# A decoder's cross-attention on one core: stacked keys loaded by pairs of heads, context split in place, one reciprocal a batch, maxima in PSUM, and GpSimd's low parts of a head in two instructions

### What does this kernel compute?

```python
q = split_heads(query @ Wq + bq)
k = split_heads(bank @ Wk + bk)
v = split_heads(bank @ Wv + bv)
scores = jnp.einsum('bhqd,bhkd->bhqk', q, k) / scale
attn = jax.nn.softmax(scores, axis=-1)
out = jnp.einsum('bhqk,bhkd->bhqd', attn, v)
out = out.transpose(0, 2, 1, 3).reshape(B, -1, D)
return out @ Wo + bo
```

### What was edited?

- The stacked keys come in by pairs of heads: eight loads of a batch, each of three instructions (four in layer 1, with the mask), with four semaphores in place of two; each is let go when the pair that used its place is done.
- Chunks 2 and 3 of the next batch's context are loaded into the place of the low part of the same chunk (`ctx_late` lies over the low part of `cT`), and the low part is written over them. They are issued once all keys of the batch are made, and no longer wait for a free half of `ctx_raw`.
- The sums are gathered by four ScalarE copies into one tile of 128 partitions, and VectorE inverts it with one instruction in place of four of 32 partitions. `rinv` and `lows` move to the place of `p`.
- The negated maxima `nraw` are in PSUM, in the last columns of the scores' tile, and no longer in SBUF.
- GpSimd's low part of a head's probabilities is made by two instructions of 128x300 in place of one of 128x600; the second counts the semaphore.
- The sum with the residual at the end of a batch stands in the next batch, after its first maximum; the root and the normalisation that follow stand one pair later.
- The first queries of a layer go by halves of the tokens, and the first four groups are loaded after half of them is out.
- The weights of the feed-forward of layer 0 are split in the last batch of its attention.

The diff, cut to its core:

```diff
...
         cT_at = top[0]
         cT = pair("cT", [P, C, KEYS])
         vv_at = top[0]
+        top[0] = cT_at + 4 * C * KEYS
+        ctx_late = at("ctx_late", [P, C, KEYS], fp32)
+        top[0] = vv_at
         vv = at("vv", [P, NKC, H // 2, VB], f32r)
         kT_at = top[0]
         kst = at("kst", [P, 2, 2, KH], f32r)
...
         qS = at("qS", [P, H, T], f32r)
         u_at = top[0]
         heads_sum = at("heads_sum", [STACK, H, T], fp32)
-        nraw, nmx = at("nraw", [T, 2], fp32), at("nmx", [T, 2, 3], fp32)
+        nmx = at("nmx", [T, 2, 3], fp32)
         top[0] = u_at
         qst = at("qst", [P, 2, 2, HALF], f32r)
         top[0] = u_at
         mask_raw, maskb = at("mask_raw", [NB, KEYS], i32), at("maskb", [NB, KEYS], fp32)
-        top[0] = raw_at + 4 * BLK
-        rinv, lows = at("rinv", [P, C, T], fp32), at("lows", [P, C, T], fp32)
         top[0] = y_at + 4 * D
         oT_hi = at("oT_hi", [P, C, T], f32r)
         top[0] = resid_at + 4 * D
...
 
         top[0] = shared_end
         pT = at("pT", [P, 4, NKC, 2 * T], f32r)
+        p_at = top[0]
+        rinv, lows = at("rinv", [P, C, T], fp32), at("lows", [P, C, T], fp32)
+        top[0] = p_at
         p = at("p", [P, 2, NKC * T], fp32)
         oraw = at("oraw", [P, C, T], fp32)
         assert top[0] <= shared_end + 2 * 4 * C * TOK
...
         ln_bank = [psO[:, :], psJ[:, :]]
         bank4 = [t[:, i:i + KA] for i in (0, KA) for t in psS]
         tx_bank = bank4
+        nraw = psS[0][0:T, KEYS + 2 * T:KEYS + 2 * T + 2]
         st_bank = [psS[1], psT]
         v_bank = [psS[1][:, 0:KA], psS[1][:, KA:2 * KA], psT[:, 0:KA], psT[:, KA:2 * KA], psS[1][:, 0:KA],
                   psS[1][:, KA:2 * KA]]
...
             v = t[0:n, j].rearrange("p r (x c) -> p r x c", x=5)
             return v[:, :, part:part + 4:3, :]
 
+        def context_part(b, c):
+
+            if c < 2:
+                return ctx_raw[:, c, :]
+            return ctx_more[:, c - 2, :] if isinstance(b, int) and b == 0 else ctx_late[:, c, :]
+
         FFN0_W = {"u1": u1, "v1": v1, "u2": u2, "v2": v2}
 
         def three(out, st, mv_, first, last, n=None):
...
                     wait(sp, w_split, n - 1)
                     sp.dma_start(raw[:, n % 2, :], d[name][i]).then_inc(raw_in[n % 2], 16)
 
-            def context(L, b, cs):
-                for c in cs:
-                    wait_apart(sp, (A.ctx_even, A.ctx_odd)[c % 2], 2 * (NB * L + b) + c // 2)
-                    sp.dma_start(ctx_raw[:, c % 2, :], d["ctxT"][c, :, bass.ds(b * KEYS, KEYS)])\
-                      .then_inc((A.ctx_in0, A.ctx_in1)[c % 2], 16)
+            def context(L, b):
+                for c in range(2):
+                    wait_apart(sp, (A.ctx_even, A.ctx_odd)[c], 2 * (NB * L + b))
+                    sp.dma_start(ctx_raw[:, c, :], d["ctxT"][c, :, bass.ds(b * KEYS, KEYS)])\
+                      .then_inc((A.ctx_in0, A.ctx_in1)[c], 16)
+
+            def context_rest(L, b):
+
+                wait_apart(sp, A.k_mm, 2 * C * (NB * L + b))
+                for c in range(2, C):
+                    sp.dma_start(ctx_late[:, c, :], d["ctxT"][c, :, bass.ds(b * KEYS, KEYS)])\
+                      .then_inc(A.more_in, 16)
 
             def context_more():
                 for c in range(2, C):
...
                 sp.dma_start(k_dram[g % 2, :, :, k0:k0 + kn], kst[:, i, :, 0:kn].bitcast(fp32))\
                   .then_inc((A.kd_out0, A.kd_out1)[i], 16)
 
-            def keys_in(L, b, g):
-
-                B = b + NB * L
+            def keys_in(L, b, t):
+
+                B, g, j = b + NB * L, t // 2, 2 * (t % 2)
                 wait_apart(sp, A.kd_out0, 16 * C * B + 16 * (g + 1))
                 wait_apart(sp, A.kd_out1, 16 * C * B + 16 * (g + 1))
-                wait_apart(sp, A.st_mm, H * B + G * (g - 1))
+                wait_apart(sp, A.st_mm, H * B + 2 * t - 6)
+                ks_in = (A.ks_in0, A.ks_in1, A.ks_in2, A.ks_in3)[t % 4]
                 for r, x in enumerate((0, 1, 0)):
-                    sp.dma_start(kS[HD * r:HD * (r + 1), g % 2, :, :].bitcast(fp32),
-                                 k_dram[g % 2, :, x, :].rearrange("(j p) n -> p j n", j=G))\
-                      .then_inc((A.ks_in0, A.ks_in1)[g % 2], 16)
+                    sp.dma_start(kS[HD * r:HD * (r + 1), g % 2, j:j + 2, :].bitcast(fp32),
+                                 k_dram[g % 2, HD * j:HD * (j + 2), x, :].rearrange("(j p) n -> p j n", j=2))\
+                      .then_inc(ks_in, 16)
                 if L == 1:
-                    sp.dma_start(kS[STACK:STACK + 1, g % 2, :, :].bitcast(fp32),
-                                 mask_dram[bass.ds(b, 1), :].unsqueeze(1).to_broadcast([1, G, KEYS]))\
-                      .then_inc((A.ks_in0, A.ks_in1)[g % 2], 16)
-
-            def queries_out(L):
-                for u in range(2 * C):
-                    m, h = u // 2, u % 2
+                    sp.dma_start(kS[STACK:STACK + 1, g % 2, j:j + 2, :].bitcast(fp32),
+                                 mask_dram[bass.ds(b, 1), :].unsqueeze(1).to_broadcast([1, 2, KEYS]))\
+                      .then_inc(ks_in, 16)
+
+            def queries_out(L, us):
+                for u in us:
+                    h, m = divmod(u, C)
                     sp.wait_ge(A.q_lo, 2 * C * L + u + 1)
                     sp.dma_start(q_dram[:, :, m, h * HALF:(h + 1) * HALF].rearrange("x p t -> p x t"),
-                                 qst[:, u % 2, :, :].bitcast(fp32)).then_inc((A.q_out0, A.q_out1)[h], 16)
+                                 qst[:, u % 2, :, :].bitcast(fp32)).then_inc((A.q_out0, A.q_out1)[u % 2], 16)
 
             def queries_in(L, b, g):
 
...
             def attention_loads(L):
                 def batch(b, last):
                     if not last:
-                        context(L, b + 1, (0, 1))
+                        context(L, b + 1)
                     keys_out(L, b, 2, 1)
-                    keys_in(L, b, 2)
+                    keys_in(L, b, 4)
+                    keys_out(L, b, 3, 0)
+                    keys_in(L, b, 5)
                     if not last:
                         queries_in(L, b + 1, 0)
-                    keys_out(L, b, 3, 0)
                     keys_out(L, b, 3, 1)
                     if not last:
-                        context(L, b + 1, (2, 3))
-                    keys_in(L, b, 3)
+                        context_rest(L, b + 1)
+                    keys_in(L, b, 6)
+                    keys_in(L, b, 7)
                     if not last:
                         queries_in(L, b + 1, 1)
                         queries_in(L, b + 1, 2)
                         keys_out(L, b + 1, 0, 0)
                         keys_out(L, b + 1, 0, 1)
                         keys_in(L, b + 1, 0)
+                        keys_in(L, b + 1, 1)
                         keys_out(L, b + 1, 1, 0)
                         queries_in(L, b + 1, 3)
                         keys_out(L, b + 1, 1, 1)
-                        keys_in(L, b + 1, 1)
+                        keys_in(L, b + 1, 2)
+                        keys_in(L, b + 1, 3)
                         keys_out(L, b + 1, 2, 0)
 
                 def first():
                     keys_in(L, 0, 0)
+                    keys_in(L, 0, 1)
                     keys_out(L, 0, 1, 0)
                     keys_out(L, 0, 1, 1)
-                    keys_in(L, 0, 1)
-                    queries_out(L)
+                    queries_out(L, range(C))
+                    sp.wait_ge(A.q_out0, 16 * C * L + 32)
+                    sp.wait_ge(A.q_out1, 16 * C * L + 32)
+                    for g in range(C):
+                        queries_in(L, 0, g)
+                    queries_out(L, range(C, 2 * C))
+                    keys_in(L, 0, 2)
+                    keys_in(L, 0, 3)
                     sp.wait_ge(A.q_out0, 16 * C * (L + 1))
                     sp.wait_ge(A.q_out1, 16 * C * (L + 1))
-                    for g in range(C):
-                        queries_in(L, 0, g)
                     keys_out(L, 0, 2, 0)
 
                 first()
...
             sp.dma_start(cols[:, :], d["cols"]).then_inc(conv_in, 16)
             sp.dma_start(kvec[:, :, :], d["kvec"]).then_inc(conv_in, 16)
             blocks("wk0", 0, 2)
-            context(0, 0, (0,))
+            context(0, 0)
             sp.dma_start(cin[:, :, :], d["xT"]).then_inc(x_in, 16)
-            context(0, 0, (1,))
             context_more()
             sp.dma_start(ident[:, :], d["ident"]).then_inc(consts_in, 16)
             row("bo", 0)
...
             blocks("wo0", 0, 2)
             sp.wait_ge(conv_done, C * (NB + 1))
             attention_loads(0)
-            sp.wait_ge(A.o_scaled, NB)
             for n, k in (("u1", 1), ("v1", 2), ("u2", 2), ("v2", 1), ("rq", 2)):
                 blocks(n, 0, k)
             sp.wait_ge(A.resid_done, NB)
...
 
             def context_lo(L, b, c):
                 wait_apart(pool, A.ctx_hi, 4 * (b + NB * L) + c + 1)
```

(105 more changed lines are left out.)

### Where does the old version spend its time?

The page is one execution under the profiler, slowest core; times in us unless marked ns, Lnnn a source line. Parts: engine busy times, 40 slices in busy tenths (PEclk is TensorE's granted clock), DMA queues, the critical chain, the costliest instruction groups (busy, mean ns, idle before and its releaser), DMA issues.

```text
span 2747.9 us, 36078 instructions
## 1 busy us (share of the span) xinstructions
PE 2259.8 (82%) x12528; PEld 2052.7 (75%) x12528; DVE 1233.8 (45%) x1674; ACT 910.9 (33%) x1539; POOL 942.4 (34%) x670
## 2 busy tenths in 40 slices
PE   4687887778875679778788787876899999999997
PEld 3676677667665568567676666766899999999997
DVE  7355655566555538625665556655551000200022
ACT  2244333433344134324333443334222222311131
POOL 4343323432334453324332343334222222222222
PEclk9788887889867787788888888987999999999998
DMA  4343434444322110144343444432121111111111
GB/s 139 101 120 95 116 96 110 106 112 107 95 64 80 28 40 0 37 137 113 99 112 100 117 108 111 109 93 65 54 61 54 61 61 61 54 61 61 57 54 44
DMA packets 123349, 226.31 MB, mean 82 GB/s; under 512 B 36824, under 2 KB 73944, under 8 KB 123160
## 3 DMA queue, kind: packets, MB, share of 16 engines
q1 hardware_dynamic: 123288, 225.51, 29.8%
HBM read 169.93 MB, written 55.53 MB: 82 GB/s over the span
## 4 chain that ended last, share of the span: by engine, by line
PE 61%; DVE 18%; DMA 8%; issue 4%; POOL 4%; ACT 3%; SPq 2%; DVEq 0%; POOLq 0%; ACTq 0%
PE psS L299 11%; PE psS L301 11%; PE psS L300 11%; DVE rinv L1105 6%; PE psO L1540 5%; PE psS L1502 3%; DVE nraw L1082 3%; DMA kS<-mask_bias 3%; PE psJ L299 3%; PE psJ L300 3%; PE psJ L301 3%; DMA kS<-k_parts 2%; DVE nmx L1089 2%; PE psS L1526 2%; PE psT L299 1%
## 5 line engine op out<-in xcount | busy, mean ns | idle before, releaser
L487 POOL TENSOR_TENSOR pT<-p,pT 128x600 fp32r<-128x600 f32 x256 | 374.6, 1470 | 763.6 <-ACT pT L742 763.2
L656 POOL TENSOR_TENSOR fw_lo<-raw,fw_hi 128x1024 fp32r<-128x1024 f32 x88 | 217.1, 2467 | 571.2 <-ACT fw_hi L899 571.2
L299 PE MATMUL psS<-hid_hi,fw_hi 128*128 128x400 f32 x1152 | 397.5, 345 | 15.4 <-DVE hid_lo L1431 10.6
L301 PE MATMUL psS<-hid_hi,fw_lo 128*128 128x400 f32 x1152 | 400.0, 347 | 0.0
L300 PE MATMUL psS<-hid_lo,fw_hi 128*128 128x400 f32 x1152 | 399.3, 347 | 0.0
L1082 DVE TENSOR_REDUCE nraw<-psS 100x1 f32<-100x722 f32 x256 | 231.8, 905 | 186.7 <-PE psS L1502 178.3
L1502 PE MATMUL psS<-kS,qS 97*100 97x512 f32 (+1 forms) x512 | 167.1, 401 | 149.6 <-DMA kS<-mask_bias 50.6
L1431 DVE TENSOR_TENSOR hid_lo<-h_act,hid_hi 128x800 fp32r<-128x800 f32 x32 | 32.2, 1079 | 555.3 <-ACT hid_hi L991 555.3
L1540 PE MATMUL psO<-pT,vv 128*96 128x200 f32 (+1 forms) x1536 | 228.1, 292 | 35.1 <-DVE heads_sum L1096 33.6
L299 PEld LDWEIGHTS psS<-hid_hi,fw_hi 128*128 128x128 f32 x1152 | 217.8, 189 | 16.3 <-issue 11.2
L1540 PEld LDWEIGHTS psO<-pT,vv 128*96 128x96 f32 (+1 forms) x1536 | 190.6, 190 | 43.2 <-issue 38.1
(11 more groups left out here) (309 smaller groups left out, 4715.2 us busy)
## 6 DMA issues: line engine op xcount, KB each, us to landing
kS<-k_parts SPq DMA_DIRECT2D x192, 361.0 KB
raw<-ffn_dram SPq DMA_DIRECT2D x88, 512.0 KB, 3.5
k_parts<-kst SPq DMA_DIRECT2D x64, 362.0 KB, 3.4
k_parts<-kst SPq DMA_DIRECT2D x64, 360.0 KB, 2.7
ctx_raw<-ctxT_dram SPq DMA_DIRECT2D x60, 361.0 KB, 3.6
qS<-q_parts SPq DMA_DIRECT2D x192, 50.0 KB, 5.0
q_parts<-qst SPq DMA_DIRECT2D x16, 400.0 KB, 2.5
raw<-wk_dram SPq DMA_DIRECT2D x4, 512.0 KB, 3.7
```

The source lines that it names most:

```text
L299: nc.tensor.matmul(out, st[0], mv_[0], start=first, stop=False)
L301: return nc.tensor.matmul(out, st[1], mv_[0], start=False, stop=last)
L487: nc.gpsimd.tensor_tensor(pT[:, h % 4, :, T:2 * T], p[:, h % 2, :].rearrange("p (k t) -> p k t", k=NKC), pT[:, h % 4, :, 0:T], ALU.subtrac ...
L656: nc.gpsimd.tensor_tensor(fw.lo[:, e, :], raw[:, e, :], fw.hi[:, e, :], ALU.subtract)\
```

### How fast was the old version?

| What | Value |
|---|---|
| time, median of 3 runs | 2744.96 us (2744.76 to 2753.94) |
| profiled execution: its own time / its span | 2749.89 / 2747.9 us |
| busy over the span: TensorE, VectorE, ScalarE, GpSimd | 82%, 45%, 33%, 34% |
| attention of layer 0, 119 to 816 us (697 us): TensorE busy, granted clock | 557.01 us, 0.82 |
| the same: VectorE, ScalarE, GpSimd busy; DMA share | 407.68, 275.83, 255.67 us; 0.39 |
| attention of layer 1, 1224 to 1912 us (688 us): TensorE busy, granted clock | 545.56 us, 0.83 |
| weights between attention and feed-forward of layer 0, 816 to 870 us (54 us): TensorE busy, granted clock | 24.26 us, 0.64 |
| last feed-forward, 1936 to 2748 us (812 us): TensorE busy, granted clock | 780.31 us, 0.98 |
| ScalarE copy of 32x400 numbers of `heads_sum` in the attention of layer 0 | 533 ns, 32 of them |

### Did it help?

New time over old: 0.931, so faster.

The changed kernel takes 2557.52 us (2555.32 to 2559.63) against 2746.41 us of the kernel before, timed with it: a ratio of 0.931, interval 0.929 to 0.933. That is 189 us less, where 291 were forecast, and 2.5 us above the upper end of the range.

The account below looks back on a forecast made before the run. Waits, not TensorE's work, were taken to bound the attention stages: about 17 us a batch, 275 us over 16, plus perhaps 25 elsewhere, gave 2445 us, set at 2455 for the next wait; range 2375 to 2555.

Parts of the forecast that it names:

- the three waits that the prediction named: In each attention batch: reciprocals at its end, the cast of the maxima, the stacked keys' load; together about 17 us a batch.
- The doubled number of key loads: Way to end slower: two more exposed key loads of 7.27 us a batch, 233 us, about 2830 us; slower had chance 0.02.
- the next wait: Allowance for some of the gain meeting another wait: the forecast was raised from 2445 to 2455 us.
- the forecast's own remark: For the cast of the maxima: if PSUM did not free it, halves of the GpSimd instruction would bound its wait.
- one reciprocal, and the clock behind it: End of a batch: one reciprocal for four saves 5.8 us net of ScalarE copies; TensorE's faster matmuls some 3 us more.
- keys by pairs and context in place: Key loads queued behind the context's second half go out several us earlier, where TensorE idled 7.27 us: 6 us a batch.
- maxima in PSUM: Cast of the maxima, 0.79 us on average, may go free of GpSimd: 2.5 us a batch counted on the path.
- outside the batches: Weights between attention and feed-forward, and half of the first queries' trip: perhaps 25 us more.

### Why was the prediction wrong?

The kernel became faster by 189 us, not by the 291 forecast. The direction was right, and the three waits that the prediction named did go. Two steps failed: it gave no price to work that the change moves, and it sized three of its terms too large. Of the 102 us between forecast and result, 55 are the first, and 47 remain without it.

**The main cause of the gain: the waits named did go, at the end of a batch above all.** TensorE's wait for the turned maxima fell from 97.1 to 6.6 us, its wait for the keys from 99.3 to none, and the two attentions together got 158 us shorter. The doubled number of key loads did not choke the queue, which the prediction had named as the way to end slower. With the four reciprocals put back alone, the changed kernel took 2643 us, 86 more: the largest part.

**The step that failed first: that the moved work costs nothing.** The sum of the forecast held back 10 us for "the next wait" and had no price for any change of order. The change also moved GpSimd's sum of residual and bias, 1.29 us, from the second pair of heads to the third, and the prediction passed over it. There it closes a gap in GpSimd's work, which then runs on without a break, in one batch from 295.34 to 304.74 us. VectorE's low part of a chunk of the context, with two inputs in SBUF, falls beside this row. It lasted 5.70 us at the median, 1.67 before; the sum of the heads stood behind it, and TensorE idled 6.8 us: this is the stall. With that one bias sum moved back to its old pair the kernel took 2502.6 us, 55 less, and VectorE's instruction 1.03 us. With VectorE's instruction given to GpSimd instead, it took 2514 us. Either edit alone removes the stall. The lower clock behind the stall is not part of its price: TensorE ran at 0.50 there with the bias sum moved back as well, and was busy for 2214 us in all, against 2212 with the stall.

Two neighbouring stories fell. One was that GpSimd's two instructions a head caused the stall: with one instruction again the kernel took 2564 us, and another VectorE instruction (the normalisation) lasted 6.67 us. The other was the forecast's own remark that halves of a GpSimd instruction would bound VectorE's wait: in the changed kernel VectorE waited across five ends of GpSimd instructions. The halves help at times: with all low parts of the context on GpSimd, the kernel took 2514 us with halves and 2578 without, and with the bias sum moved back they changed nothing (2503 and 2506).

The trace of the kernel before already held the sign. The prediction read a cast of 1.49 us beside one GpSimd instruction of 1.47; a few microseconds later another cast lasted 2.27 us, across the end of the same bias sum and to the end of the instruction behind it:

```profile
592.88 1.31 POOL L520 TENSOR_TENSOR resid<-x_res,rows 100x512 f32<-100x512 f32 x1
593.35 2.27 DVE L1089 CAST nmx<-nraw 100x2 fp32r<-100x2 f32 x1
594.14 1.47 POOL L487 TENSOR_TENSOR pT<-p,pT 128x600 fp32r<-128x600 f32 x1
```

The Trainium skill says in "GPSIMD Engine Reference", section Specifications, that GpSimd shares its SBUF interfaces with VectorE, with contention for VectorE instructions in a 2-port mode or with two SBUF inputs. The trace agrees for the low part of the context, which has two inputs in SBUF: 0.90 us with GpSimd idle, 5.70 beside its row. The cast of the maxima and the normalisation read one tensor, and no row shows in which mode they ran; but the cast took 161 ns at the median and 165 at most from PSUM, and 324 and up to 2064 ns from SBUF, in kernels that differ in that alone. The Trainium skill's "SBUF — State Buffer", section "SBUF: two separate sides", says that whoever starts first holds the shared pair of ports for the whole instruction. If the blocked engine always came next, which the Trainium skill does not say there, that would bound a wait by one instruction; in the trace 5.7 us is longer than any GpSimd instruction there (1.74 us).

**The terms that were too large.** The first three were undone one at a time in the kernel with the bias sum moved back, where the stall does not mask them; the last is read from the lengths of stretches in the traces before and after, and was not undone:

| Term | Forecast, 16 batches | Measured |
|---|---|---|
| one reciprocal, and the clock behind it (8.8 us a batch) | 141 us | 96 us |
| keys by pairs and context in place (6 us) | 96 us | 50 us |
| maxima in PSUM (2.5 us) | 40 us | 24 us |
| outside the batches | 25 us | about 37 us |

The reciprocal was counted as 5.8 us a batch of waiting and 3 us of a higher clock, 93 and 48 us in all. With the four back, TensorE waited 62 us longer (50 of it for the turned maxima, 3.6 us at most at a time, as it makes values meanwhile) and was busy 39 us longer with the same matmuls. So the clock was sized nearly right, and the wait too large.

The keys' wait was counted at nearly its full length. With both edits to their loads undone (when a load is let go, and where the context's second half lands; the loads stayed halved), TensorE waited 70.6 us for the keys, but 16.9 less for the summed heads. Undone alone, each edit left the time of the changed kernel within error, so there either sufficed; without the stall this was not tried.

The maxima's cast does go free in PSUM, but in the changed kernel putting the maxima back in SBUF made it 20 us faster: the earlier wait let GpSimd run dry before the costlier instruction came.

Outside the batches the forecast was low. The stretch between attention and feed-forward of layer 0, whose weights are now split in the last batch, fell from 54 to 22 us, and the stretches ahead of the two attentions by about 5.

**What stays open.** The measured terms make 207 us, and the sum with the residual in the next batch 12 to 17 more; with the bias sum moved back the kernel is 244 us under the kernel before. Some 20 us are in no single edit, and it was not settled whether they lie in what the edits do together. The place of the normalisation and of the root, each one pair later, was not tried alone.

**A faster version.** The forecast's 2455 us were reached only by further edits to the order: bias sum in its old pair, VectorE's low part of the context between two maxima, GpSimd's last one after the first head of its pair. This kernel took 2454.3 us; that it meets the forecast is chance, since the forecast had none of these edits.

### What carries over to other kernels?

An instruction of VectorE that works in SBUF can wait for a whole row of GpSimd instructions, not for one. Here that held for one that reads two tensors, and for a normalisation and a cast that read one. When an edit moves GpSimd's work, list what stands next to it without a gap, and which VectorE instruction falls there; a long duration with no releaser, beside a busy GpSimd, is the sign. And price a removed wait by what the waiting engine really loses, not by the length of the instructions that go, and undo each part alone in the final kernel: here a part that saved 24 us in one order cost 20 in another.

### What did the runs show of the hardware?

VectorE's instructions lasted across the boundaries between GpSimd instructions that follow one another at once: 5.72 us across five of them, and 8.33 us for a normalisation that takes 0.55 us elsewhere. Each ended 0.3 to 0.8 us after GpSimd's row, so it is read as having been passed over until then. Sometimes VectorE did get in, between two halves of a head (1.67 us, 1.03 us); what decides it was not settled.

TensorE's granted clock stood at 0.50, its lower level, from 306 to 314 us, after 6.8 us of idling, and in the kernel with the bias sum moved back it was 0.50 from 290 to 303 us. There it was 0.97 in the 6 us ahead, in which TensorE was busy for 3.44 us and idled 2.1 us at the end: a short stall was followed by 13 us at the lower level.
